# All four full blocks of the next group's maps contracted in rounded passes, with half of the products made a group earlier

## The chip, the cores and the metric

The kernel runs on one core of one Trainium2 chip. The metric is the device time of one execution in microseconds, the median of a few runs. TensorE is PE in the profile, VectorE is DVE, ScalarE is ACT, GpSimd is POOL, and SyncE is SP, which here only issues transfers.

## The reference

A recommendation tower. For each of 1024 samples, 32 fields are looked up in 32 tables, each a row of 32 numbers. Two layers of pairwise products follow, and a small multilayer perceptron closes:

```python
e = jnp.stack([tbl_f[ids[:, f]] for f in range(32)], axis=1)       # (1024, 32, 32)
x0 = prev = e
for W in (filter_0, filter_1):                                     # (1, 1024, 128), (1, 4096, 128)
    z = jnp.einsum('bhd,bmd->bhmd', x0, prev)                      # products of fields and maps
    z = z.reshape(b, h * m, d)
    cur = jax.nn.relu(jnp.einsum('bpd,pn->bnd', z, W[0]))          # 128 maps
    prev = cur; outs.append(cur)
z = jnp.sum(jnp.concatenate(outs, axis=1), axis=-1)                # (1024, 256)
h = relu(concat([z, dense_ctx]) @ W_top1 + b_top1)
h = relu(h @ W_top2 + b_top2)
y = h @ W_top3
```

## The kernel before

The work is cut into 64 groups. A group is 128 samples by 4 of the 32 positions of a row, so 512 columns. Within it, the first layer's maps are 128 by 512, and the second layer is made from them.

**The second layer of group G** is the bulk. For each of the 4 tiles of 128 columns (samples) and each of 8 fills of 4 fields, `fill` (L845) multiplies the maps by the second filter into a PSUM bank of 512 columns. Full precision is had from three passes in the rounded type fp32r, which PE takes in one pass each: low part of the maps by high part of the filter (L849), high by low (L850), high by high (L851). The group runs in 8 steps. A step has four fills: two into the s banks, which ACT scales by the fields into `scaled` (L521, eight 128x128 instructions), and two into the v banks, which DVE scales and adds in a chain (L701, eight 128x128 instructions). There are 2 s banks, so PE's fill of a step waits for ACT's scaling of the step before (L860), and 4 v banks, so PE's fill waits for DVE's chain of two steps before (L863). A duo is four steps. When DVE and ACT are through with a duo, POOL folds its `scaled` half in three halving additions (L384) and one into `total` (L390), then issues two gathers of later table rows (L370). ACT waits with the first step of each duo until the fold of that same half, one group earlier, is done (L511). DVE waits there for ACT's first scalings (L691).

**The first layer of group G+1** is made between the steps of group G. The products of 32 fields by 32 fields, without double ones, are 5 blocks of 128 rows: 4 full and a last one. ACT copies early rows of G+2 (`take_early`), PE transposes them after step 1 (L761), ACT copies the result out after step 2 (`take_turned`, L461), and SP writes it to memory and loads it back in the wanted orders (`spread_group`): once into `repeated` (L340) and five times into `pairs` (L344, L345). `pairs` and `repeated` have two buffers each, by the parity of the group. ACT copies one half of `repeated` into the PSUM bank `spread` (`copy_repeated`, L476), and DVE multiplies all 5 blocks of `pairs` by it in place (`make_pairs`, L642), for 256 columns at a time. The bank holds one half, so the second copy waits for the first product.

The contraction of these blocks with the first filter goes into `maps_sum`. Blocks 0 and 1 are contracted in fp32 (`contract`, L777). Blocks 2 and 3 are contracted in three fp32r passes (`contract_rounded`, L790, L791, L794): ACT rounds the products into `rounded` (`round_pairs`, L485), DVE takes the difference as `rests` (`take_rests`, L648). The last block is held in one pass by its rounded value (`take_last`, L493) and its rest in one tile (L772). From `maps_sum` ACT makes `maps_high` (L467), DVE `maps_low` (L654) and the running sum (L663).

The order is written out by hand with constants such as `PAIRS_AFTER = [0, 2]`: after the instructions of that step of group G, each engine's queue holds the named work for G+1 or G+2. Waits are on counting semaphores. The order before, after the step of the same number:

- step 0: ACT copies half 0 of `repeated` of G+1 and the early rows of G+2, DVE makes half 0 of the products of G+1
- step 1: PE transposes the early rows of G+2
- step 2: ACT copies half 1 of `repeated` of G+1 and the transposed rows of G+2, DVE makes half 1 of the products
- step 3: ACT rounds both halves of blocks 2 and 3 and the last block, DVE takes the rests of blocks 2 to 4
- step 4: PE contracts blocks 0 and 1 in fp32, ACT takes the fields of G+1
- step 5: PE does the rounded passes and the rests of blocks 2 and 3; DVE pools the totals of G-1
- step 6: PE contracts the last block, ACT and DVE split the maps
- step 7: DVE adds the maps to the running sum

## Time and profile before

| | |
|---|---|
| time, median of 3 runs | 1750.13 us (1750.08 to 1750.32) |
| profiled execution, its own time | 1750.55 us |
| its span, first to last instruction | 1748.8 us |
| PE busy | 1697.0 us, 97% |
| DVE busy | 1554.5 us, 89% |
| POOL busy | 1500.4 us, 86% |
| ACT busy | 1363.3 us, 78% |
| granted TensorE clock, mean | 1.00 |

The span is that of one execution taken by the hardware profiler; the execution's own time is 1.7 us more than its span. Busy is the time in which the engine had at least one instruction running; instructions of one engine overlap a little at their ends, so an instruction's start-to-start distance is shorter than its duration. Waits on semaphores aren't counted as busy.

### The profile page before, as it was taken

To read this page: it belongs to the slowest core of one execution; us is meant where nothing else is said; L and a number is where in the kernel's file an instruction comes from. 1 tells how busy PE (TensorE), PEld (TensorE's weight loads), DVE (VectorE), ACT (ScalarE), POOL (GpSimd) and SP (SyncE) were. 2 spreads that over 40 slices of the span, in tenths; PEclk is the share of its full clock that TensorE was granted. 3 is DMA by queue.
4 is the path that set the end of the run, shared out by engine and by line. 5 is a ranking of instruction groups with operands and counts; after the bars stand their busy time and mean duration, and the time that the engine had idled before them with its cause. 6 is when DMAs were issued, how large, how long until landed. Compare 5 with 4: busy or idle time off the path is not lost.

```text
span 1748.8 us, 35120 instructions
## 1 busy us (share of the span) xinstructions
PE 1697.0 (97%) x7037; PEld 1310.8 (75%) x7037; DVE 1554.5 (89%) x4780; ACT 1363.3 (78%) x4706; POOL 1500.4 (86%) x791
## 2 busy tenths in 40 slices
PE   0899999999999999999999999999999999999999
PEld 0577777777777777777777777777777777777774
DVE  3689999999999999999999999999999999999983
ACT  2487888887888888888788888888878878888884
POOL 7498999989989899998998999989899887777774
PEclk9999999999999999999999999999999999999999
DMA  4212212221221221221122122122122212212200
GB/s 101 86 45 79 80 52 70 80 67 55 80 81 43 79 80 45 78 80 61 61 80 73 50 81 81 44 78 80 53 69 80 70 52 78 78 42 75 78 1 1
DMA packets 87283, 115.80 MB, mean 66 GB/s; under 512 B 15752, under 2 KB 37576, under 8 KB 87257
## 3 DMA queue, kind: packets, MB, share of 16 engines
q1 hardware_dynamic: 78777, 110.80, 19.8%
q0 software_dynamic: 8192, 4.21, 1.6%
q10 hardware_dynamic: 288, 0.52, 0.1%
q14 instruction: 20, 0.16, 0.0%
q8 instruction: 6, 0.10, 0.0%
HBM read 107.22 MB, written 8.26 MB: 66 GB/s over the span
## 4 chain that ended last, share of the span: by engine, by line
PE 97%; SPq 2%; DMA 0%; DVE 0%; issue 0%; ACT 0%
PE inner L851 27%; PE inner L849 27%; PE inner L850 27%; PE maps_sum L777 6%; PE maps_sum L790 2%; PE maps_sum L794 2%; PE maps_sum L791 2%; SPq L252 1%; PE maps_sum L772 1%; PE inner L919 1%; PE inner L831 1%; PE inner L912 0%; PE inner L907 0%; PE maps_sum L761 0%; SPq L257 0%; DMA dense_in<-in_dense_ctx 0%
## 5 line engine op out<-in xcount | busy, mean ns | idle before, releaser
L521 ACT ACTIVATE scaled<-inner,fields 128x128 f32<-128x128 f32 x4096 | 1113.8, 383 | 279.8 <-PE inner L851 255.8
L384 POOL TENSOR_TENSOR scaled<-scaled 128x2048 f32<-128x2048 f32 (+2 forms) x384 | 1149.4, 2993 | 144.1 <-DVE scaled L701 121.2
L701 DVE SCALAR_TENSOR_TENSOR scaled<-inner,fields,scaled 128x128 f32<-128x128 f32 x4096 | 1129.8, 341 | 115.1 <-PE inner L851 82.4
L849 PE MATMUL inner<-filter_high,maps_low 128*128 128x512 f32 x2048 | 839.4, 410 | 1.4 <-DVE maps_low L654 1.4
L851 PE MATMUL inner<-filter_high,maps_high 128*128 128x512 f32 x2048 | 809.1, 395 | 0.0
L850 PE MATMUL inner<-filter_low,maps_high 128*128 128x512 f32 x2048 | 807.4, 394 | 0.0
L849 PEld LDWEIGHTS inner<-filter_high,maps_low 128*128 128x128 f32 x2048 | 385.8, 188 | 113.5 <-issue 24.2
L850 PEld LDWEIGHTS inner<-filter_low,maps_high 128*128 128x128 f32 x2048 | 386.4, 189 | 97.9 <-issue 15.0
L851 PEld LDWEIGHTS inner<-filter_high,maps_high 128*128 128x128 f32 x2048 | 385.3, 188 | 90.5
L370 POOL DMA_INDIRECT embedded<-in_tbl,ids_all x256 | 246.2, 962 | 70.0 <-issue 48.2
L642 DVE TENSOR_TENSOR pairs<-pairs,spread 128x1280 f32<-128x1280 f32 x126 | 186.6, 1481 | 0.2 <-issue 0.2
L777 PE MATMUL maps_sum<-pairs,filter_sum 128*128 128x512 f32 x260 | 122.1, 592 | 0.0
L648 DVE TENSOR_TENSOR rests<-pairs,rounded 128x1536 fp32r<-128x1536 f32 (+1 forms) x64 | 110.6, 1728 | 0.8 <-ACT rounded L493 0.8
L390 POOL TENSOR_TENSOR total<-scaled 128x256 f32<-128x256 f32 x128 | 94.7, 740 | 10.0
L485 ACT ACTIVATE rounded<-pairs 128x512 fp32r<-128x512 f32 x126 | 82.8, 657 | 20.3 <-DVE pairs L642 20.3
L777 PEld LDWEIGHTS maps_sum<-pairs,filter_sum 128*128 128x128 f32 x260 | 49.2, 189 | 37.4 <-issue 31.2
L476 ACT ACTIVATE spread<-repeated 128x256 f32<-128x256 f32 x126 | 55.3, 439 | 0.0
L676 DVE SCALAR_TENSOR_TENSOR spread<-total,spread 128x128 f32<-128x128 f32 x192 | 54.3, 283 | 0.1
L790 PE MATMUL maps_sum<-rounded,filter_low 128*128 128x512 f32 x126 | 49.7, 394 | 0.0
L791 PE MATMUL maps_sum<-rounded,filter_high 128*128 128x512 f32 x126 | 49.4, 392 | 0.0
L493 ACT ACTIVATE rounded<-pairs,last_mask 128x512 fp32r<-128x512 f32 x64 | 45.3, 709 | 2.8 <-DVE pairs L631 2.8
L467 ACT ACTIVATE maps_high<-maps_sum 128x512 fp32r<-128x512 f32 x64 | 38.3, 599 | 10.4 <-PE maps_sum L772 1.3
(84 smaller groups left out, 507.4 us busy)
## 6 DMA issues: line engine op xcount, KB each, us to landing
pairs<-wrapped_fields SPq DMA_DIRECT2D x313, 256.0 KB, 4.5
repeated<-wrapped_fields SPq DMA_DIRECT2D x63, 256.0 KB
wrapped_fields<-early_t SPq DMA_DIRECT2D x126, 64.0 KB
embedded<-in_tbl,ids_all POOLq DMA_INDIRECT x256
top<-in_W_top SPq DMA_DIRECT2D x2, 256.0 KB, 3.1
top<-in_W_top SPq DMA_DIRECT2D x1, 512.0 KB, 5.0
pairs<-wrapped_fields ACTq DMA_DIRECT2D x2, 256.0 KB, 4.9
ids_all<-in_ids SPq DMA_DIRECT2D x1, 112.0 KB, 2.3
```

What stands on the lines that cost most here:

```text
L370: pool.indirect_dma_start(embedded[:, f, bt * WIDTH:(bt + 1) * WIDTH], None, tables[f][:, :], bass.IndirectOffsetOnAxis(ap=ids_all[:, bt, ...
L384: nc.gpsimd.tensor_tensor(tiles[:, :, 0:width], tiles[:, :, 0:width], tiles[:, :, width:2 * width], ALU.add).then_inc(folded, 1)
L390: nc.gpsimd.tensor_tensor(here, tiles[:, :, 0:MAPS], tiles[:, :, MAPS:2 * MAPS], ALU.add).then_inc(folded, 1)
L521: last = nc.scalar.activation(scaled[:, duo, a, at:at + MAPS], s_banks[a][:, c * MAPS:(c + 1) * MAPS], ACT.Copy, scale=fields[:, par, j, i ...
L642: nc.vector.tensor_tensor(blocks, blocks, again, ALU.mult).then_inc(pairs_ready, 1)
L648: nc.vector.tensor_tensor(rests[:, first - ROUNDED:, :], pairs[:, par, first:, :], rounded[:, first - ROUNDED:, :].bitcast(fp32), ALU.subt ...
L701: nc.vector.scalar_tensor_tensor(out=acc, in0=v_banks[step % 2 * 2 + a][:, c * MAPS:(c + 1) * MAPS], scalar=fields[:, par, duo * 2 + a, h: ...
L777: nc.tensor.matmul(maps_sum[:, :], filter0_sum[:, t, :], pairs[:, par, t, :], start=(t == 0), stop=False).then_inc(block_contracted, 1)
L790: nc.tensor.matmul(maps_sum[:, :], filter0_low[:, at, :], rounded[:, at, :], start=(t == 0), stop=False)
L849: nc.tensor.matmul(y[:, :], low, filter1_high[:, cols], start=True, stop=False)
L850: nc.tensor.matmul(y[:, :], high, filter1_low[:, cols], start=False, stop=False)
L851: nc.tensor.matmul(y[:, :], high, filter1_high[:, cols], start=False, stop=True).then_inc(inner_ready, 1)
```

## The change

All four full blocks are now contracted in the three fp32r passes (`ROUNDED = 0`), so `rounded` and `rests` hold five blocks instead of three, and `filter0_high` and `filter0_low` four instead of two. The eight rounded passes are issued after step 4, the four rest passes after step 5. The first half of the products of G+2 is made after step 7 of group G (for group 1 still after step 0 of group 0), the second half of those of G+1 after step 1. ACT rounds in three instructions: half 0 of blocks 0 and 1 after step 1 (128x512), half 0 of blocks 2 and 3 after step 2 (128x512), half 1 of all four after step 3 (128x1024). DVE takes all rests, 128x2560, in one instruction after step 3. To make room, the sums of the first filter and the start's `twice` lie in the memory of `total`.

```diff
-PAIRS_AFTER = [0, 2]
-ROUNDED = 2
-FULL_AFTER, HIGH_AFTER, RESTS_AFTER, LAST_CONTRACT_AFTER = 4, 5, 5, 6
-REPEAT_AFTER = [0, 2]
-LAST_COPIES, ROUND_AFTER, REST_AFTER = 3, 3, 3
+FIRST_HALF_AFTER, SECOND_HALF_AFTER = 7, 1
+ROUNDED = 0
+FULL_AFTER, HIGH_AFTER, RESTS_AFTER, LAST_CONTRACT_AFTER = 4, 4, 5, 6
+REPEAT_FIRST_AFTER, REPEAT_SECOND_AFTER = 7, 1
+LAST_COPIES, LAST_AFTER, REST_AFTER = 3, 3, 3
+ROUNDS = [(1, 0, slice(0, FULL // 2)), (2, 0, slice(FULL // 2, FULL)), (3, 1, slice(0, FULL))]
...
-            def round_pairs(G, par, half):
+            def round_pairs(G, par, half, blocks):
                 act.wait_ge(pairs_ready, (G - 1) * 2 + BLOCKS + half + 1)
-                if half == 0:
-                    act.wait_ge(block_contracted, G * BLOCKS)
+                act.wait_ge(block_contracted, G * BLOCKS)
                 cols = slice(half * HALF, (half + 1) * HALF)
-                nc.scalar.activation(rounded[:, 0:FULL - ROUNDED, cols], pairs[:, par, ROUNDED:FULL, cols],
+                nc.scalar.activation(rounded[:, blocks, cols], pairs[:, par, blocks, cols],
                                      ACT.Copy).then_inc(pairs_rounded, 1)
...
-                    for half in range(2):
-                        if more1 and step == REPEAT_AFTER[half]:
-                            copy_repeated(G + 1, 1 - par, half)
+                    if more2 and step == REPEAT_FIRST_AFTER:
+                        copy_repeated(G + 2, par, 0)
+                    if not positive(G) and step == 0:
+                        copy_repeated(G + 1, 1 - par, 0)
+                    if more1 and step == REPEAT_SECOND_AFTER:
+                        copy_repeated(G + 1, 1 - par, 1)
...
-                    if more1 and step == ROUND_AFTER:
-                        round_pairs(G + 1, 1 - par, 0)
-                        round_pairs(G + 1, 1 - par, 1)
+                    for at, half, blocks in ROUNDS:
+                        if more1 and step == at:
+                            round_pairs(G + 1, 1 - par, half, blocks)
+                    if more1 and step == LAST_AFTER:
                         take_last(G + 1, 1 - par)
...
-                    dve.wait_ge(pairs_rounded, G * 2)
+                    dve.wait_ge(pairs_rounded, G * len(ROUNDS))
...
-                    for half in range(2):
-                        if more1 and step == PAIRS_AFTER[half]:
-                            make_pairs(G + 1, 1 - par, half)
+                    if not positive(G) and step == 0:
+                        make_pairs(G + 1, 1 - par, 0)
+                    if more1 and step == SECOND_HALF_AFTER:
+                        make_pairs(G + 1, 1 - par, 1)
...
+                    if more2 and step == FIRST_HALF_AFTER:
+                        make_pairs(G + 2, par, 0)
```

## Rows read from the trace of the kernel before

**Rows 1.** The page: busy time of each engine, and the chain by engine.

```profile
PE 1697.0 (97%) x7037; PEld 1310.8 (75%) x7037; DVE 1554.5 (89%) x4780; ACT 1363.3 (78%) x4706; POOL 1500.4 (86%) x791
...
PE 97%; SPq 2%; DMA 0%; DVE 0%; issue 0%; ACT 0%
```

**Rows 2.** The chain in order of time: start us, us, what.

```profile
82.17 1.72 PE maps_sum L777 x4
...
1628.88 1.72 PE maps_sum L777 x4
```

**Rows 3.** PE's timeline, steps 1 to 3 of a group: start, us, instruction.

```profile
1001.36 0.40 PE L851 MATMUL inner<-filter_high,maps_high 128*128 128x512 f32 x1
...
1001.94 0.39 PE L850 MATMUL inner<-filter_low,maps_high 128*128 128x512 f32 x1
...
1004.72 0.40 PE L850 MATMUL inner<-filter_low,maps_high 128*128 128x512 f32 x1
```

**Rows 4.** ACT's timeline: first group, then steps 2 and 3 of the same group.

```profile
74.53 2.18 ACT L521 ACTIVATE scaled<-inner,fields 128x128 f32<-128x128 f32 x8 [0.72 <-PE inner L851]
...
1002.60 2.18 ACT L521 ACTIVATE scaled<-inner,fields 128x128 f32<-128x128 f32 x8 [0.72 <-PE inner L851]
1004.62 0.44 ACT L476 ACTIVATE spread<-repeated 128x256 f32<-128x256 f32 x1
1004.92 0.33 ACT L461 ACTIVATE early_t<-maps_sum 128x128 f32<-128x128 f32 x1
1005.39 2.18 ACT L521 ACTIVATE scaled<-inner,fields 128x128 f32<-128x128 f32 x8
...
1008.44 0.63 ACT L485 ACTIVATE rounded<-pairs 128x512 fp32r<-128x512 f32 x1 [0.35 <-DVE pairs L642]
1008.97 0.71 ACT L493 ACTIVATE rounded<-pairs,last_mask 128x512 fp32r<-128x512 f32 x1
```

**Rows 5.** SP's timeline: the last load of that group.

```profile
1010.46 0.60 SPq L345 DMA_DIRECT2D pairs<-wrapped_fields  x1
```

**Rows 6.** The view of the tile `pairs`: landings of all its loads.

```profile
DMA to landing us min/median/max: 3.2/4.5/6.4
```

**Rows 7.** DVE's timeline: first group, four groups earlier, then the same group.

```profile
73.50 1.49 DVE L642 TENSOR_TENSOR pairs<-pairs,spread 128x1280 f32<-128x1280 f32 x1 [0.21 <-issue]
...
907.26 1.74 DVE L648 TENSOR_TENSOR rests<-pairs,rounded 128x1536 fp32r<-128x1536 f32 x1
...
998.12 0.68 DVE L663 SCALAR_TENSOR_TENSOR pooled_wide<-maps_sum,pooled_wide 128x512 f32 x1
999.25 2.16 DVE L701 SCALAR_TENSOR_TENSOR scaled<-inner,fields,scaled 128x128 f32<-128x128 f32 x8 [0.45 <-ACT scaled L521]
1001.39 1.49 DVE L642 TENSOR_TENSOR pairs<-pairs,spread 128x1280 f32<-128x1280 f32 x1
1002.79 4.22 DVE L701 SCALAR_TENSOR_TENSOR scaled<-inner,fields,scaled 128x128 f32<-128x128 f32 x16
...
1010.40 1.74 DVE L648 TENSOR_TENSOR rests<-pairs,rounded 128x1536 fp32r<-128x1536 f32 x1
```

**Rows 8.** POOL's timeline, the same two groups; 5.71 and 6.01 are single instructions.

```profile
906.74 0.94 POOL L370 DMA_INDIRECT embedded<-in_tbl,ids_all  x1 [0.30 <-issue]
907.78 5.71 POOL L384 TENSOR_TENSOR scaled<-scaled 128x2048 f32<-128x2048 f32 x1
...
998.35 8.46 POOL L384 TENSOR_TENSOR scaled<-scaled 128x2048 f32<-128x2048 f32 x3 [0.51 <-DVE scaled L701]
...
1009.05 0.94 POOL L370 DMA_INDIRECT embedded<-in_tbl,ids_all  x1 [0.30 <-issue]
1010.62 6.01 POOL L384 TENSOR_TENSOR scaled<-scaled 128x2048 f32<-128x2048 f32 x1 [0.62 <-DVE scaled L701]
...
1020.57 0.74 POOL L390 TENSOR_TENSOR total<-scaled 128x256 f32<-128x256 f32 x1
...
1022.73 0.94 POOL L370 DMA_INDIRECT embedded<-in_tbl,ids_all  x1 [0.30 <-issue]
```

More of the change, by code:

```diff
@@ L107, in dlrm_tower @@
         identity = sb("identity", [P, P])
-        filter0_sum = sb("filter0_sum", [P, BLOCKS, MAPS])
         filter1_full = sb("filter1_full", [P, FIELDS * MAPS])
@@ L122, in dlrm_tower @@
         early_t = sb("early_t", [P, P])
-        twice = sb("twice", [P, TILES, 2 * FIELDS])
         repeated = sb("repeated", [P, 2, COLS])
@@ L144, in dlrm_tower @@
         total = sb("total", [P, 2, COLS])
+        no_total = total[:, :, :].rearrange("p a c -> p (a c)")
+        filter0_sum = no_total[:, 0:BLOCKS * MAPS].rearrange("p (t n) -> p t n", t=BLOCKS)
+        twice = no_total[:, BLOCKS * MAPS:BLOCKS * MAPS + TILES * 2 * FIELDS].rearrange("p (j f) -> p j f", j=TILES)
         pooled0_wide = sb("pooled0_wide", [P, BATCH_TILES * COLS])
@@ L788, in contract_rounded @@
                             pe.wait_ge(turned_copied, turned_before(G))
-                        pe.wait_ge(pairs_rounded, G * 2)
+                        pe.wait_ge(pairs_rounded, G * len(ROUNDS))
                         nc.tensor.matmul(maps_sum[:, :], filter0_low[:, at, :], rounded[:, at, :], start=(t == 0), stop=False)
```

## The prediction

> **What bounds the kernel now.** I read the page's busy shares and chain first [rows 1]. PE is busy 97% of the span and carries 97% of the chain that ended last, at a granted clock of 1.00, with the fills (L849 to L851) and the contractions of the next group's maps (L772 to L794) on it. So the time is PE's time, until another engine makes it wait; DVE (89%), POOL (86%) and ACT (78%) are near enough for that to be the real question. The chain in order of time [rows 2] gives the beat: from the first appearance of L777 to the one 60 groups later is 1546.71 us, 25.78 a group. It also prices what goes: the two fp32 contractions of a group (four pieces) take 1.72 us, 0.86 each.
>
> PE's timeline [rows 3] gives the slot of one fp32r matmul: L850 of step 2 to L850 of step 3 is 12 slots in 2.78 us, and two slots with the transpose between them take 0.58, so the transpose adds 0.12. A group is 96 fill slots, 7 contraction slots, 0.12 and 1.72; from 25.78 the slot is (25.78 - 1.84) / 103 = 0.2324 us. Step 2 begins at 1001.94 - 0.23 = 1001.71, so this group begins at T = 996.03 and the next at 1021.81. Times below are after T.
>
> **The saving on PE.** Removed: 1.72. Added: six fp32r passes, 6 x 0.2324 = 1.39. The rounded blocks' high passes come after step 4, where the fp32 pair stood, their rests after step 5. A group becomes 96 + 13 slots + 0.12 = 25.45 us, 0.33 less. It happens in 63 groups (group 0's own maps keep the fp32 path): 63 x 0.326 = 20.5 us. New step starts: 0, 2.79, 5.69, 8.48, 11.27, 15.92, 19.64, 22.66, then 25.45.
>
> **ACT, step by step.** ACT has no room for a late fill. PE reuses a fill bank one step later, and the eight scalings take 2.18 us, 2.02 to the next instruction's start [rows 4]. They start 0.89 after the step does (1002.60 against 1001.71). The fills of step 2 end 1004.78, and PE reloads the second of those two banks at about 1004.95: 0.17 or less in hand. In steps without a contraction behind them, ACT must therefore finish within PE's step. Start to start a copy of the repeated half costs 0.30, a 128x512 rounding 0.53 (0.63 long; I take 0.54), the last block 0.71 at most; the turned copy is 0.13 shorter than its 0.33, by the copy ahead of it (0.44 long, 0.30 apart), so 0.20. A 128x1024 rounding is not in the trace. From 256 elements (0.44) to 512 (0.63) is 0.19, so at least 0.63 + 2 x 0.19 = 1.01, and at most two whole roundings, 1.26; I take 1.09, nearer the slope, 0.97 start to start.
> Step 1: 2.02 + 0.30 + 0.54 = 2.86, against 2.90 to the next ready fill. Step 2: 2.02 + 0.20 + 0.54 = 2.76 against 2.79. Step 3: 2.02 + 0.97 + 0.62 = 3.6, 0.8 late into step 4; before, it was 1.4 late there (1009.6 against 1008.16), because the second rounding waited for DVE, and PE's work after step 4 covered it. That cover grows from 1.72 to 8 x 0.2324 = 1.86. Step 7: 2.02 + 0.30 against 2.79. So nothing reaches PE, but with 0.03 to 0.04 in steps 1 and 2. If the cost is not hidden, the upper end is no overlap at all: step 1 2.18 + 0.44 + 0.63 = 3.25, step 2 2.18 + 0.33 + 0.63 = 3.14, 0.70 us a group. I take 0 to 0.05, nearest the measured spacings, and 0.5 us in all.
> [...]
>
> **The transfers.** Half 0 of the products now needs its loads at the end of the group in which they are issued. The last of them is issued at 1010.46 and takes 0.60, T + 15.0; landing takes at most 6.4, so T + 21.4 [rows 5, 6]. ACT's copy wants the repeated tile at 22.66 + 0.89 + 2.02 = 25.6 and DVE the rest later. Four us to spare: cost 0. SP's queue keeps its order, and nothing is queued there behind a new wait.
>
> **DVE.** Its costs start to start [rows 7]: eight chain instructions 2.07 (sixteen in 4.22, less 0.08 of overlap), half a product 1.40 (1001.39 to 1002.79), the maps' pooling 0.60 (0.68 long). The 2560-element rests are new. From 1280 elements (1.49 and the like) to 1536 (1.74) is 0.25 to 0.27, about 1.03 ns an element, so 1.74 + 1.05 = 2.80; bounds 2.74 (at 0.98 ns) and 2.93 (at a product's whole 1.49 / 1280 = 1.16 ns). DVE ended step 7's chain at 998.12, T + 2.09. Now: pooling to 2.69, half 0 to 4.09, step 0 to 6.16, step 1 to 8.23, half 1 to 9.63 (ACT's copy is ready at 6.1), step 2 to 11.70, step 3 to 13.77, rests to 16.5, step 4 to 18.6. Before, step 0 started at 3.22 after waiting for ACT, so the new order spends 0.87 there. PE refills a DVE bank two steps later: step 0's must be free by 5.69 + 1.16 = 6.85 (0.7 in hand), step 2's by 12.4 (0.7), step 4's by 20.8. PE wants the rests by 18.5. From step 5 on DVE waits for PE as now, and the maps' low half is as late after PE as now. Its busy time grows from 1554.5 [rows 1] by 63 x 1.05 to 1620.7 of some 1730, 94%: full, not over.
>
> **POOL, and whom it holds.** Beside the products a three-step fold takes 8.46, beside the rests it is longer [rows 8]: its first instruction took 6.01 when it started 0.22 behind the rests and 5.71 when 0.52 behind; both end 4.49 after the rests end (1016.63 - 1012.14; 913.49 - 909.00). So POOL stands still while DVE runs an instruction with two SBUF inputs, whenever it wanted to start. The rests thus cost POOL as much as themselves: 11.64 for the second duo's fold and gathers (998.35 to 1009.99), 13.05 for the first's (1010.62 to 1023.67), 24.69 now; with 1.05 more 25.74, over the new 25.45. But a start inside the shadow costs nothing. New rests end 16.57; the fold and total 9.17 later, 25.74 (1021.31 - 1012.14); ACT's step 0 wants it at 26.34, 0.6 in hand (1.4 now). Gathers end 2.36 later, 28.10, next T + 2.65; the second duo's fold starts there instead of at 2.32, is done at 12.0, ahead of ACT's step 4 (13.0), and its gathers end 14.4, inside the shadow that runs to 16.57. Cost 0, as long as gathers can run beside the rests: one at 906.74 ran 0.42 us beside the rests of 907.26 and took 0.94, as the others [rows 7, 8]. If they can't, the 25.74 stands in the 52 groups that gather.
> SBUF — State Buffer in the Trainium skill (Who interferes with whom) has this as a lock that the first comer holds for its whole instruction. The trace agrees for the order rests first; the other order is a rival below.
>
> **The start.** In group 0 half 0 is still made in step 0, 73.50 to 74.99 [rows 7]. ACT's copy of half 1, now after step 1, must wait for it: 75.0 instead of about 73.7 [rows 4], then 0.30 and a rounding 0.54, so step 2's fills begin at 75.9 instead of 74.53. They end 78.1, where PE wanted the second bank at 76.9: 1.2 us, once. Bounds 0.7 and 1.9. Splitting all of filter 0 lengthens two instructions near 39 us by 0.2 each, while PE waits for dense data until 46 us: 0.
>
> **Sum.** The profiled execution: span 1748.8 - 20.5 + 1.2 + 0.5 = 1730.0; its own time was 1750.55, 0.4 over the median, so the median 1750.13 becomes 1731.3.
>
> **Rivals.**
> ACT slips: the 0.03 in hand isn't there and each overrun in steps 1 and 2 reaches PE. From 0.33 us a group it eats all; at no overlap 0.70 x 63 = 44 us, 1775. For it: no slack; against: the measured spacings. A small slip, 0.1 a group, gives 1737.
> POOL becomes the bound: gathers held by the rests. 52 x (25.78 - 25.74) + 11 x 0.33 = 5.7 less, with the start 1746. Against it, the gather above.
> The lock flips (the other side): the rests wait for ACT's rounded last block. It is ready at 8.48 + 0.89 + 2.02 + 0.97 + 0.71 = 13.07, DVE ends step 3's chain at 13.77. If ACT is over 0.7 later, POOL's fold, released by the same chain, starts first. If DVE then stands still for POOL's instruction as POOL now does for DVE's, it waits 4.5 us: the rests end at 21.1 where PE wants them at 18.5, +2.6 x 63 = 164 us, about 1895. The Trainium skill's lock, named above, says just this of an instruction that comes second. Against it: now 0.7 in hand too (1009.68, 1010.40), and POOL's gathers run until 14.4.
> The saving is absent because PE isn't helped: fp32 costs 0.86 and three passes 0.70 by rows, so only if a rounded pass costs 0.29; nothing speaks for it.
>
> **Chances.** The sum 0.70 (own range 1729 to 1735); small ACT slip 0.12 (1735 to 1746); POOL bound 0.07 (1744 to 1750); ACT slip above 0.33 a group 0.06; lock 0.05. The range 1729 to 1744 leaves out the last three and a little of the second. Changes under 0.2%, 3.5 us, can hardly be told from none. Faster 0.84, same 0.05, slower 0.11.
>
> **What would show it.** L777 only eight records in the first group's maps; 12 contraction slots and then a period of 25.45; ACT's fills of steps 2 and 3 starting 0.89 behind PE's steps; rests of 2.80; POOL's first fold some 6.6 us long, ending 4.49 behind the rests; gathers at 0.94 beside them. Wrong if fills wait on ACT, if rests wait on POOL, or if ACT waits on POOL at step 0.

## The result: 1788.37 us, slower by 2.2%

The changed kernel took 1788.37 us (median of four, 1787.91 to 1788.95), the kernel before 1750.11 (1749.38 to 1750.32) beside it: a ratio of 1.0219, 95% interval 1.0203 to 1.0235. The forecast was 1731.3, in 1729 to 1744. It missed by 57 us and on the wrong side, and none of its rivals is the main part of what happened. The profiled execution has a span of 1786.6 us at a granted clock of 0.999, so TensorE's clock has no part in it.

The page of the changed kernel answers to [rows 1]: busy time by engine, the queue that carries the engines' own instructions (packets, MB, share of 16 DMA engines), and the chain by engine.

```profile
PE 1696.5 (95%) x7163; PEld 1326.4 (74%) x7163; DVE 1604.9 (90%) x4780; ACT 1406.2 (79%) x4769; POOL 1565.4 (88%) x791
...
q14 instruction: 165, 1.35, 0.3%
...
PE 81%; issue 9%; DVE 5%; SPq 2%; POOL 2%; DVEq 1%; ACT 0%; DMA 0%; ACTq 0%; POOLq 0%
```

The same queue on the page of the kernel before:

```profile
q14 instruction: 20, 0.16, 0.0%
```

Two lines tell the story to a reader who looks for them. The chain, 97% PE before, is 81% PE, and its second part is "issue", time in which an engine waited for nothing that the profile shows: 9% of 1786.6 is 161 us. (That is not the loss itself: some 90 us of it are the 27 long pieces shown next, the rest is hundredths between DVE's instructions.) And 165 packets of instructions came in where 20 did.

The chain in order of time (start, us, what) shows one piece of "issue" that stands out. It comes back in every second group.

```profile
1021.98 3.23 issue
```

DVE's timeline at that place (start, us, instruction, in brackets the idle time before it and what ended it) answers to [rows 7]:

```profile
1007.15 2.82 DVE L655 TENSOR_TENSOR rests<-pairs,rounded 128x2560 fp32r<-128x2560 f32 x1
...
1021.13 0.68 DVE L670 SCALAR_TENSOR_TENSOR pooled_wide<-maps_sum,pooled_wide 128x512 f32 x1
1021.81 1.49 DVE L649 TENSOR_TENSOR pairs<-pairs,spread 128x1280 f32<-128x1280 f32 x1
1025.45 4.22 DVE L708 SCALAR_TENSOR_TENSOR scaled<-inner,fields,scaled 128x128 f32<-128x128 f32 x16 [2.15 <-PE inner L861]
...
1048.80 1.48 DVE L649 TENSOR_TENSOR pairs<-pairs,spread 128x1280 f32<-128x1280 f32 x1
1050.20 4.23 DVE L708 SCALAR_TENSOR_TENSOR scaled<-inner,fields,scaled 128x128 f32<-128x128 f32 x16
```

DVE does nothing from 1023.30 to 1025.45. The view puts it down to PE, but in the next group the same chain follows the same product at once (1048.80, then 1050.20), 4.0 us after PE begins the group instead of 6.4, so PE's fill was not what was missing. What stands at this place in the code is the end of the loop over pairs of groups. The record of DVE's branch is followed up to 3.6 us later by the first instruction of the loop's next turn (916.10 to 919.65, two pairs of groups earlier; 3.30 in the median of 29 turns); in the kernel before the same two records are 0.29 us apart (894.93 to 895.22). The product at 1021.81 is issued just ahead of the branch and hides 1.4 us of that.

PE's timeline (answers to [rows 3]) and PE's waits (line, what for: us in all, times, longest) show the price:

```profile
1012.27 1.09 PE L804 MATMUL maps_sum<-rests,filter_high 128*128 128x512 f32 x4
...
1027.66 0.50 PE L859 MATMUL inner<-filter_high,maps_low 128*128 128x512 f32 x1 [1.10 <-DVE scaled L708]
...
1039.38 1.10 PE L804 MATMUL maps_sum<-rests,filter_high 128*128 128x512 f32 x4
```

```profile
PE inner L859 <- DVE scaled L708: 33.8, 28, 1.4
PE inner L859 <- ACT scaled L524: 4.8, 3, 3.3
```

From the rests' passes of one group to those of the next is 27.11 us here, and 25.6 in the group after. Over the whole run:

```
start to start of the four rests' passes, us     one group   the next   first of them at
kernel before (the fp32 pair, L777)                25.77       25.79        62.38*
changed kernel                                     27.1        25.6         86.61
e4 and e5 (no stop, few gathers)                   25.4        25.4        97.14, 86.39
* of group 0's maps; the next is at 82.01
```

27.1 + 25.6 is 52.7 for two groups, against 51.56 before and 50.9 forecast. The stop comes 29 times, so that is 33 us lost against before; one group of 30.68 in place of 25.6 (gather 113, at the end of this document) makes up the rest of the 38. The start has no part in them: PE begins group 1 at 93.34 here and at 93.69 in the kernel before.

POOL's timeline answers to [rows 8], and shows a second step of the prediction broken:

```profile
1006.23 0.96 POOL L374 DMA_INDIRECT embedded<-in_tbl,ids_all  x1
1007.50 3.29 POOL L374 DMA_INDIRECT embedded<-in_tbl,ids_all  x1 [0.31 <-DVE scaled L708]
1010.81 8.50 POOL L388 TENSOR_TENSOR scaled<-scaled 128x2048 f32<-128x2048 f32 x3
```

The gather that starts at 1007.50, 0.35 after the rests (1007.15 to 1009.97, above), takes 3.29 us instead of 0.94, and ends 0.82 behind them.

### The profile page after: what moved, and what is told of

Same layout as the page of the kernel before. It is cut to its first block, busy times and chain, and to the rows that moved or that the text cites. A ratio compares the mean times of both kernels' runs of the same rounds, so it can differ in the third digit from the quotient of the medians.

```text
span 1786.6 us, 35531 instructions
## 1 busy us (share of the span) xinstructions
PE 1696.5 (95%) x7163; PEld 1326.4 (74%) x7163; DVE 1604.9 (90%) x4780; ACT 1406.2 (79%) x4769; POOL 1565.4 (88%) x791
## 4 chain that ended last, share of the span: by engine, by line
PE 81%; issue 9%; DVE 5%; SPq 2%; POOL 2%; DVEq 1%; ACT 0%; DMA 0%; ACTq 0%; POOLq 0%
PE inner L859 23%; PE inner L861 22%; PE inner L860 22%; DVE scaled L708 4%; PE maps_sum L804 3%; PE maps_sum L801 3%; PE maps_sum L800 3%; POOL scaled L388 1%; SPq L256 1%; PE maps_sum L782 1%; PE inner L929 1%; PE inner L841 1%; PE inner L922 0%; PE inner L917 0%; ACT scaled L524 0%
## 5 line engine op out<-in xcount | busy, mean ns | idle before, releaser
L859 PE MATMUL inner<-filter_high,maps_low 128*128 128x512 f32 x2048 | 823.1, 402 | 40.9 <-DVE scaled L708 33.8
L374 POOL DMA_INDIRECT embedded<-in_tbl,ids_all x256 | 298.3, 1165 | 69.2 <-issue 31.9
L655 DVE TENSOR_TENSOR rests<-pairs,rounded 128x2560 fp32r<-128x2560 f32 (+1 forms) x64 | 179.2, 2800 | 0.8 <-ACT rounded L496 0.8
L488 ACT ACTIVATE rounded<-pairs 128x512 fp32r<-128x512 f32 x189 | 156.9, 830 | 0.0
L801 PE MATMUL maps_sum<-rounded,filter_high 128*128 128x512 f32 x252 | 99.0, 393 | 0.0
L800 PE MATMUL maps_sum<-rounded,filter_low 128*128 128x512 f32 x252 | 99.0, 393 | 0.0
L804 PE MATMUL maps_sum<-rests,filter_high 128*128 128x512 f32 x252 | 69.0, 395 | 0.0
L804 PEld LDWEIGHTS maps_sum<-rests,filter_high 128*128 128x128 f32 x252 | 47.3, 188 | 11.4
L800 PEld LDWEIGHTS maps_sum<-rounded,filter_low 128*128 128x128 f32 x252 | 47.3, 188 | 11.1
L801 PEld LDWEIGHTS maps_sum<-rounded,filter_high 128*128 128x128 f32 x252 | 47.3, 188 | 10.7
```

The source lines that it names most:

```text
L374: pool.indirect_dma_start(embedded[:, f, bt * WIDTH:(bt + 1) * WIDTH], None, tables[f][:, :], bass.IndirectOffsetOnAxis(ap=ids_all[:, bt, ...
L655: nc.vector.tensor_tensor(rests[:, first - ROUNDED:, :], pairs[:, par, first:, :], rounded[:, first - ROUNDED:, :].bitcast(fp32), ALU.subt ...
L800: nc.tensor.matmul(maps_sum[:, :], filter0_low[:, at, :], rounded[:, at, :], start=(t == 0), stop=False)
L801: nc.tensor.matmul(maps_sum[:, :], filter0_high[:, at, :], rounded[:, at, :], start=False, stop=False)
L804: nc.tensor.matmul(maps_sum[:, :], filter0_high[:, at, :], rests[:, at, :], start=False, stop=False).then_inc(block_contracted, 1)
L859: nc.tensor.matmul(y[:, :], low, filter1_high[:, cols], start=True, stop=False)
```

## The experiments

Each time is a median beside runs of the kernel before on the same chip, the ratio is to those, with its 95% interval. "Place" in the table is a row of one-column DVE writes into a spare tile ahead of the group loop, which moves the loop in DVE's code and does nothing else.

```
run                        edit                                          us       ratio
e1  after, place 96                                                   1750.20   1.0002 [0.9992, 1.0011]
e2  before, place 8                                                   1797.10   1.0270 [1.0252, 1.0287]
e7  before, place 96                                                  1750.22   1.0001 [0.9992, 1.0010]
e11 after, place 60                                                   1772.74   1.0131 [1.0112, 1.0149]
e13 after, place 130                                                  1785.94   1.0199 [1.0182, 1.0216]
e14 after, place 84                                                   1749.93   0.9997 [0.9987, 1.0007]
e3  after, no gathers in the groups                                   1791.09   1.0237 [1.0220, 1.0254]
e4  after, place 96, no gathers in the groups                         1740.00   0.9945 [0.9929, 0.9962]
e5  after, place 96, 32 gathers in all                                1728.92   0.9883 [0.9868, 0.9898]
e6  after, place 96, gathers 3 and 1                                  1762.78   1.0078 [1.0064, 1.0092]
e8  after, place 96, rests a step later                               1845.68   1.0553 [1.0536, 1.0569]
e9  e6, pooled folds at the end                                       1742.25   0.9956 [0.9943, 0.9970]
e10 after, place 96, pooled folds at the end                          1736.01   0.9917 [0.9902, 0.9933]
e12 e9 with place 1                                                   1795.10   1.0255 [1.0239, 1.0270]
```

### The place of the loop in DVE's code: e1, e2, e7

```diff
+            for n in range(96):          # e2: 8, on the kernel before; e7: 96, on the kernel before
+                nc.vector.memset(spare[:, n:n + 1], 0.0)
             dve.wait_ge(filter0_loaded, 16 * PAIR_LOADS)
```

> The changed kernel with 96 tiny memsets of a spare tile in DVE's queue while it waits for the first filter's loads (before its loop), nothing else. Theory F (code fetch): in the trace of the changed kernel DVE's next instruction comes 3.5 us after the loop's branch, once in two groups, with some five 8 KB instruction packets each time; the kernel before shows 0.3 us and none. The loop has the same 338 instructions in both traces and begins 5 instructions later; so it is its place in the code that counts, and 96 instructions more move it to another place. Expected: no gap at the branch, instruction packets near 40 instead of 184, time 1731 to 1752 (what is left above 1731 is POOL's held gather). Theory G (gathers held by the rests are all of the loss): padding does nothing, 1788. Theory A (ACT slips): 1788 too.

> The kernel before with 8 tiny memsets ahead of DVE's loop. Theory F: the loop moves by 8 instructions, past the place where the changed kernel has it (5), and the refetch appears here too: 3.5 us between the branch and the next instruction, 2.3 us more than the 1.2 that DVE has there now; with 1.4 in hand at step 2 PE loses about 0.9 in each of 30 turns, 1777. If theory F is wrong: 1750.

> Control: the kernel before with the 96 memsets. Theory F (it is the place of DVE's loop in the code that costs): 96 further lies in a good place again, as for the changed kernel, so 1750 as without them. If the memsets themselves or any shift cost: over 1755. With the run of 8 it tells a place from a shift.

e1 took 1750.20: 96 instructions more, 38 us less than the changed kernel. e2 took 1797.10: eight instructions more, 47 us more than the kernel before, where 1777 was expected. (The 184 and 40 packets of e1's expectation take in those ahead of the span and those of the other queue, which the page's q14 line leaves out.) The instruction queue and the chain of e2:

```profile
q14 instruction: 165, 1.35, 0.2%
...
PE 84%; issue 6%; DVE 6%; SPq 2%; POOL 1%; DVEq 1%; ACT 0%; DMA 0%; ACTq 0%; POOLq 0%
```

and the queue of e1:

```profile
q14 instruction: 21, 0.17, 0.0%
```

e7 shows that the added instructions themselves cost nothing that can be measured (1.0001). So the kernel before was near the edge of the same fault: its loop needs only to begin a few instructions later. The changed one begins 5 later (DVE has 236 records ahead of the loop before, 241 after, and 338 in the loop in both), and that is what the 38 us hang on. In a good place both kernels take the same time (e7 1750.22, e1 1750.20): the change as it stands gains nothing.

The records of the instruction packets say why. In the changed kernel the same five packets of 8 KB come in on every turn of the loop:

```
after DVE's branch, us      0.45   1.0    3.9    15.1   33.2      (third turn at 330.98 us)
DVE's instruction of the turn  1     1      7      81    211
kernel before, same turn     no packet
```

The last two are 130 instructions apart, so a packet holds about 128. DVE asks for the next one as it crosses into a new one. The loop of 338 instructions therefore begins some 47 behind the head of a packet (128 - 81) and, with 47 + 338 = 385, just touches a fourth; five instructions earlier it fits in three (3 x 128 = 384). With three nothing is fetched again, with four all is.

### The rule of place: e11, e13, e14

```diff
-            for n in range(96):
+            for n in range(60):          # e13: 130; e14: 84
```

> The changed kernel with 60 memsets instead of 96. If any large shift of DVE's loop helps: 1750. If the place counts in blocks of 8 KB (128 instructions, as the packets are sized), then a loop of 338 fits into 3 blocks only when it begins in the first 46 of one; the kernel before does, the changed one is 5 beyond, 96 more brings it back and 60 more doesn't: 1788, with some 160 packets of instructions.

> The changed kernel with 130 one-column DVE instructions ahead of its group loop; nothing else differs, and all is computed. In the trace of the changed kernel DVE fetches a packet of 8 KB when it is 81 instructions past the branch and again at 211, 130 apart, so a packet is taken to hold about 128 instructions, and the loop (338) to begin some 47 behind the head of one: it then touches four packets' worth; the kernel before, 5 earlier, touches three. Theory A (packets of 128 instructions, refetched when the loop touches four of them): 130 more move the loop by one packet and 2, so it touches four again: about 1788 us, some 165 packets, DVE stopped 3.2 us once in two groups. Theory B (what counts is a piece of 256 instructions, of which the loop must not touch three): 130 more put the loop where 256 leaves it 177 instructions behind the head or 49 behind it, according to which half it was in; by the runs so far (0 good, 5, 8 and 65 bad, 96 and 101 good) only the whole range from 83 to 256 can be good, so 135 is good: about 1750 us and some 21 packets.

> The changed kernel with 84 one-column DVE instructions ahead of its group loop; nothing else differs. Theory A (the loop touches three packets' worth of 128 instructions from a start between 0 and 45 behind a packet's head): 46 to 50 and 84 is 130 to 134, 2 to 6 behind the next head: three packets' worth, about 1750 us, some 21 packets. Theory B (256) also has 1750 here. That place matters in another way than by packets (any distance over some 90 is good, or only 96): 1770 to 1788 us and some 165 packets.

e14 took 1749.93 with 21 packets and e13 1785.94 with

```profile
q14 instruction: 166, 1.36, 0.2%
```

So a loop 130 instructions further on has the fault again (e13), and the near edge lies somewhere from 66 to 89, as the rule of 128 has it (e14). Pieces of 256 are refuted by e13: the same 135 instructions behind the place of before would have been good. The places, counted from the kernel before: 0 good; 5, 6 (e12), 7 (e3), 8 and 65 bad; 89, 101 (and 96 on the kernel before) good; 135 bad. By the rule a loop of 338 fits three packets from 47 starts in 128. That it is packets of 128 that count is the simplest rule that fits all these places and the packets' size, not a thing measured to the instruction: e12 and e3 move the loop by 1 and 2 and their packets come in at the same numbers, 81 and 211, so the 47 is known to a few instructions only, and no other length of loop was run.

e11 was to be like the one or the other, and was neither: 166 packets, but 1772.74 us. Its DVE timeline:

```profile
908.97 1.47 DVE L652 TENSOR_TENSOR pairs<-pairs,spread 128x1280 f32<-128x1280 f32 x1
911.82 2.16 DVE L711 SCALAR_TENSOR_TENSOR scaled<-inner,fields,scaled 128x128 f32<-128x128 f32 x8 [1.38 <-PE inner L864]
```

The branch is at 908.80, the product starts 0.17 behind it instead of 0.10 ahead, and the instruction after the product comes 2.78 behind the branch instead of 3.55. The packets of its turns come in at DVE's instructions 28, 154 and 283, again some 128 apart. So 1.38 us are lost instead of 2.15, and PE's wait is 0.7 at most instead of 1.4. It loses 22.5 us to e1 where the changed kernel loses 38.2. That the loop is fetched again goes by the packets that it touches; how long it stops DVE depends on the place too. Why the instructions come sooner in e11 isn't shown.

The Trainium skill, Runtime: NRT & Kernel Launch (Instruction fetch mechanics), says that a taken branch whose target is out of the current window forces a fetch of it before execution goes on. The trace agrees with that, at 3.3 us in the median from the branch to the first instruction of the next turn. It gives a block as 16 KiB, 256 instructions; the packets here are 8 KB, and the place repeats at 128. The measurement decides.

### The gathers: e3, e4, e5

```diff
             for n in range(GROUPS * DUOS):
                 fold_duo(...)
-                first = FIELDS + AHEAD + n * GATHERS
-                for bt, f in rows[first:first + GATHERS]:
-                    gather(bt, f)
```

e3 and e4 gather only the first 48 rows of the table, e5 only the first 32; the tiles of the others hold a constant. e4 and e5 have the loop moved by 96 as well.

> The changed kernel without the 208 gathers inside the groups: the rows of later samples are filled with a constant by two memsets at the start, so the output isn't the reference's. DVE's loop stays at its bad place (2 instructions later still). Theory F: the code fetch alone is left; DVE begins step 0 about 2.2 us late in every other group, 0.7 of it in hand, so 30 x 1.5 = 45 us over 1731: 1776. Theory G: 1731. Both matter: 1776, and the difference to 1788 is what the held gathers cost.

> Both: no gathers inside the groups (constant rows, output isn't the reference's) and DVE's loop moved by 96 instructions. Theories F and G together: nothing is left of either loss, a group takes 25.45 us and the time is 1731. If ACT's steps 1 and 2 overrun (theory A) it stays above: 0.1 us a group makes 1737.

> The changed kernel with DVE's loop moved (95 memsets of a spare tile and one of the rows), only the 32 gathers of the first 128 samples, all other rows a constant, so the output isn't the reference's; the run without gathers before it still waited 27 us for its 48th gather at the start, 21 more than the changed kernel. Theory G says that the changed kernel's schedule reaches the forecast once no gather is held: 25.47 us a group and, without that start, 1731. Rival: a further 9 us of steady loss, 1740 as in the run before.

In e3 and e4 ACT's first groups wait for the 48th gather and the beat starts 11 us later (e4: 97.14 instead of 86.4), which belongs to the edit; e5 has no such wait. So e3's 1791.09, above the changed kernel's 1788.37, says nothing by itself. From PE's start of group 1 to its start of group 63, e3 takes 1627.8 us and the changed kernel 1636.3. Of these 8.6 us, 5 are the one group of 30.68, which e3 doesn't have, and a stop that is 0.1 us shorter in e3 (DVE idle for 2.04 instead of 2.15 in the median) makes another 3 over 29 turns. The held gathers themselves are left with next to nothing: while DVE stops once in two groups, POOL has time for them. The same stretch is 1576.7 in e5, 51 less than in e3, and 1598.2 in the kernel before. The stop alone costs these 51 us, more than was expected (e3 at 1776).

e4 and e5 both run at the period forecast. e4's PE timeline:

```profile
1013.07 1.09 PE L807 MATMUL maps_sum<-rests,filter_high 128*128 128x512 f32 x4
...
1038.54 1.09 PE L807 MATMUL maps_sum<-rests,filter_high 128*128 128x512 f32 x4
```

25.47 us in this group, 25.44 in the mean of 62. e5, with a loop in a good place and nothing for POOL to gather, takes 1728.92 where 1731.3 was forecast for all the work. Its ACT and DVE timelines let every step of the walk be read:

```profile
1009.56 2.18 ACT L523 ACTIVATE scaled<-inner,fields 128x128 f32<-128x128 f32 x8 [0.34 <-PE inner L863]
...
1015.25 2.18 ACT L523 ACTIVATE scaled<-inner,fields 128x128 f32<-128x128 f32 x8
...
1018.05 2.18 ACT L523 ACTIVATE scaled<-inner,fields 128x128 f32<-128x128 f32 x8
1020.07 1.11 ACT L487 ACTIVATE rounded<-pairs 128x1024 fp32r<-128x1024 f32 x1
...
1021.63 2.23 ACT L523 ACTIVATE scaled<-inner,fields 128x128 f32<-128x128 f32 x8
```

```profile
1011.37 1.48 DVE L651 TENSOR_TENSOR pairs<-pairs,spread 128x1280 f32<-128x1280 f32 x1
...
1016.90 1.48 DVE L651 TENSOR_TENSOR pairs<-pairs,spread 128x1280 f32<-128x1280 f32 x1
...
1022.43 2.81 DVE L657 TENSOR_TENSOR rests<-pairs,rounded 128x2560 fp32r<-128x2560 f32 x1
```

With T = 1009.56 - 0.89 = 1008.67, the forecast has the fills of steps 2 and 3 at T + 6.58 = 1015.25 and T + 9.37 = 1018.04, the two products at 1011.36 and 1016.90, the rests at 1022.44. Every one is within 0.01.

So with the place mended (e1), what is left between 1750.20 and e5's 1728.92 lies with the gathers. e1's POOL timeline, and ACT's and PE's at the end of it:

```profile
1321.70 3.37 POOL L375 DMA_INDIRECT embedded<-in_tbl,ids_all  x1
...
1326.33 8.50 POOL L389 TENSOR_TENSOR scaled<-scaled 128x2048 f32<-128x2048 f32 x3
1334.91 0.73 POOL L395 TENSOR_TENSOR total<-scaled 128x256 f32<-128x256 f32 x1
```

```profile
1335.94 2.17 ACT L525 ACTIVATE scaled<-inner,fields 128x128 f32<-128x128 f32 x8 [2.16 <-POOL total L395]
```

```profile
1337.13 0.50 PE L862 MATMUL inner<-filter_high,maps_low 128*128 128x512 f32 x1 [0.95 <-ACT scaled L525]
```

Read from the top: a gather held by the rests, the second gather and the fold behind it, ACT's step 0 waiting for the total, PE waiting for ACT's fill. In e1 38 gathers are longer than 1.5 us, from the one at 286.66 on. They do not weigh alike: of the 21 us over e5, 13 are in five groups of 26.8 to 32.4 us (the one above takes 26.97), and the other gathers share 8.

That a gather behind the rests is held could have been read before the change. In the kernel before two of the 256 gathers stand so. POOL's timeline, then DVE's:

```profile
521.56 1.52 POOL L370 DMA_INDIRECT embedded<-in_tbl,ids_all  x1 [0.30 <-issue]
...
1242.28 2.61 POOL L370 DMA_INDIRECT embedded<-in_tbl,ids_all  x1 [0.31 <-issue]
```

```profile
520.51 1.75 DVE L648 TENSOR_TENSOR rests<-pairs,rounded 128x1536 fp32r<-128x1536 f32 x1
...
1242.32 1.75 DVE L648 TENSOR_TENSOR rests<-pairs,rounded 128x1536 fp32r<-128x1536 f32 x1
```

Both gathers end 0.8 behind the rests, at 523.08 against 522.26 and at 1244.89 against 1244.07, and the second had started 0.04 us ahead of them.

### What pushes the gathers into the rests: e6, e9, e10, e12

```diff
# e6: three gathers after the first duo's fold, one after the second's
-                first = FIELDS + AHEAD + n * GATHERS
-                for bt, f in rows[first:first + GATHERS]:
+                first = FIELDS + AHEAD + n // 2 * (2 * GATHERS) + n % 2 * 3
+                for bt, f in rows[first:first + (3, 1)[n % 2]]:
# e10: the folds of pooled0_wide, in e1 one after every eighth group, moved behind the last gathers
+POOLED_AT = [2 * g for g in (53, 54, 55, 56, 57, 58, 60, 63)]
-                if left == 1:
-                    fold_pooled(bt)
+                if n in POOLED_AT:
+                    fold_pooled(POOLED_AT.index(n))
# e9: both; e12: both, with 1 instruction ahead of the loop instead of 96
```

All of them compute everything.

> Everything computed: the changed kernel, DVE's loop moved by 96 instructions, and the four gathers of a group issued three after the first duo's fold and one after the second's, instead of two and two. The one gather should start about 0.4 us ahead of the rests. Theory G (a gather is held only if it starts beside the rests, one that started earlier is not): it takes 0.95, POOL's first fold starts in the rests' shadow, the group is 25.47 and the time 1731. If a gather that starts 0.4 ahead is held too: about 1750, as with padding alone. If the three gathers after the first duo make the second duo's fold too late for ACT's step 4: some tenths a group, 1740 to 1760.

> Everything computed: as the run with gathers three and one (1762.8, but 25.45 us in most of its groups), and POOL's two additions that fold pooled0 of 128 samples (1.2 us, once in 8 groups, ahead of the second duo's fold) put off to groups 53 to 63, where POOL has no gathers left. In the run before these 1.2 us pushed the fold's last addition beside the rests, where it took 3.4 us and ACT waited 4.4 us, once in 8 groups. If that is the whole of what is left, the time is 1729 to 1731, faster than both kernels. If another stall stands behind it: 1735 or more.

> DVE's loop moved and the pooled0 additions put off, gathers two and two as in the changed kernel. What the held gather costs by itself in every group with gathers: the fold behind it starts 0.8 us after the rests' end, ACT's step 0 comes 0.3 to 0.4 us late, 52 x 0.4 = 20 us over the run without it: 1748 to 1750. If the once-in-8 hitch was most of the loss with padding alone: 1735.

> The run with gathers and pooled0 additions moved, but one memset instead of 96, so that DVE's loop stays in its bad place. Everything else is then as in the best version: the refetch alone, 3.2 to 3.5 us at every second group of DVE, of which 0.7 is in hand and some was hidden before: 30 x 1.5 to 1.9 us above 1730, 1775 to 1787.

e6 keeps every gather clear of the rests, and none is longer than 1.5 us. Its period is 25.45 in seven groups of eight and 30.05 in the eighth, six times, and 31.40 once more (from gather 226 on, below), so it is slower than e1. POOL and then ACT in the eighth:

```profile
690.81 0.75 POOL L402 TENSOR_TENSOR pooled_wide<-pooled_wide 128x256 f32<-128x256 f32 x1
691.65 0.46 POOL L405 TENSOR_TENSOR pooled_wide<-pooled_wide 128x128 f32<-128x128 f32 x1
692.06 8.51 POOL L389 TENSOR_TENSOR scaled<-scaled 128x2048 f32<-128x2048 f32 x3
700.65 3.37 POOL L395 TENSOR_TENSOR total<-scaled 128x256 f32<-128x256 f32 x1
```

```profile
704.40 1.92 ACT L525 ACTIVATE scaled<-inner,fields 128x128 f32<-128x128 f32 x7 [4.41 <-POOL total L395]
```

The two small folds take 1.2 us and push the fold behind them so far that its last instruction (the total, 0.74 otherwise) starts 0.03 behind the rests (700.62, 2.82) and stands still until they end. The same 1.2 us, ahead of a gather instead of a total, is what started e1's held gathers. e10 puts those folds off and leaves the gathers as they are: 1736.01 us. Its POOL timeline early and late:

```profile
1002.88 0.94 POOL L376 DMA_INDIRECT embedded<-in_tbl,ids_all  x1 [0.31 <-issue]
1003.84 10.54 POOL L390 TENSOR_TENSOR scaled<-scaled 128x2048 f32<-128x2048 f32 x3
1014.46 0.74 POOL L396 TENSOR_TENSOR total<-scaled 128x256 f32<-128x256 f32 x1
...
1258.35 3.08 POOL L376 DMA_INDIRECT embedded<-in_tbl,ids_all  x1 [0.30 <-issue]
```

and DVE's:

```profile
1003.22 2.81 DVE L658 TENSOR_TENSOR rests<-pairs,rounded 128x2560 fp32r<-128x2560 f32 x1
...
1257.80 2.81 DVE L658 TENSOR_TENSOR rests<-pairs,rounded 128x2560 fp32r<-128x2560 f32 x1
```

At 1002.88 the gather is 0.34 ahead of the rests and takes 0.94; at 1258.35 it is 0.55 behind and takes 3.08. I had expected 1748 to 1750 of e10, with a held gather in every group as in e1, and 1735 if the pooled folds were most of the loss. It is the second: the gathers fall 0.3 us on the good side of the rests until a single disturbance (gather 226, below) pushes them over at 1233 us; after it 8 are held, and every second period is 25.9 instead of 25.45. e9, expected at 1729 to 1731, came at 1742.25: its periods are 25.44 but for two, of 31.25 and 31.98. The first, in POOL's timeline:

```profile
505.34 0.95 POOL L376 DMA_INDIRECT embedded<-in_tbl,ids_all  x1 [3.26 <-issue]
```

A gather starts 3.26 us late without a cause in the profile, and the last halving of the fold behind it then lands beside the rests (514.78, 3.72 us instead of 1.30; the rests at 514.47), so the total comes late as in e6 (ACT waits 5.76, PE 4.03). e12, the same without the place, was expected at 1787 at most and took 1795.10. It loses 52.9 us to e9: with POOL's troubles out of the way the stop at the branch costs more than the 38.2 between the changed kernel and e1, because e1 has 21 us of its own to lose to the gathers.

e10 is the fastest version that does all the work: 0.8% below the kernel before and 2.9% below the changed one. The kernel before wasn't run with its pooled folds put off, so the 0.8% is that of the change and this edit together. Of its 1735.2 us of span, 8.4 are over e5's 1726.8: 4.8 for the one long period (30.27) and 8 held gathers' 0.45 in every second group, 1.8, as the largest parts.

### The lock from the other side: e8

```diff
-FULL_AFTER, HIGH_AFTER, RESTS_AFTER, LAST_CONTRACT_AFTER = 4, 4, 5, 6
-LAST_COPIES, LAST_AFTER, REST_AFTER = 3, 3, 3
+FULL_AFTER, HIGH_AFTER, RESTS_AFTER, LAST_CONTRACT_AFTER = 4, 4, 6, 6
+LAST_COPIES, LAST_AFTER, REST_AFTER = 3, 3, 4
```

> The changed kernel, DVE's loop moved by 96 instructions, the rests taken after step 4 instead of 3 and contracted after step 6 instead of 5. POOL's first fold (4.6 us for its first instruction) is then running when DVE's instruction with two SBUF inputs comes. If the second comer waits for the first's whole instruction (the lock that my rival priced): the rests' record starts some 2 us late or lasts 5 us, DVE falls behind, 1800 to 1900. If DVE goes first whenever it comes, POOL's fold is 7.3 us and DVE's rests 2.8: no gather is held, 1731 to 1745.

DVE, then POOL in e8:

```profile
1009.75 2.16 DVE L711 SCALAR_TENSOR_TENSOR scaled<-inner,fields,scaled 128x128 f32<-128x128 f32 x8 [1.79 <-ACT scaled L525]
1011.83 3.63 DVE L658 TENSOR_TENSOR rests<-pairs,rounded 128x2560 fp32r<-128x2560 f32 x1
```

```profile
1008.12 10.97 POOL L389 TENSOR_TENSOR scaled<-scaled 128x2048 f32<-128x2048 f32 x3
```

Here POOL's fold is running first. The rests take 3.63 us instead of 2.80: 0.83 until POOL's first instruction (4.6 us, to about 12.7) is over, and then their own 2.80. So the wait goes both ways, by who comes first, as SBUF — State Buffer in the Trainium skill (Who interferes with whom) has it. The kernel as a whole took 1845.68 us, with a period of 27.27: PE waits 99.7 us in 64 groups for the maps' low half, which the later rests hold up. That is the price of the place, more than of the lock.

## Why the prediction was wrong, by its steps

- **The code itself was left out: the step that made the time wrong.** The sum has no term for it: that the loop's branch costs 0.29 us was taken as given. It costs 3.3 in the median once the loop touches a fourth packet, which 5 more instructions ahead of it do. This term, put at nothing, is 38.2 us between the changed kernel and e1 and 52.9 between e12 and e9, and turns a gain into the loss. Nothing in the rows that were read for the sum speaks of it; the page of before had the line (20 packets of instructions), but not that it stood at the edge.
- **The saving on PE: right.** Forecast 25.45 a group; e4 25.44 in the mean, e5 25.43, and 25.41 to 25.48 in undisturbed groups of e6, e9 and e10.
- **ACT: right.** The 0.03 us in steps 1 and 2 were there: fills within 0.01 of the walk. The 1024-element rounding, bounded at 1.01 to 1.26 and taken at 1.09, is 1.11.
- **Transfers and DVE's walk: right.** PE waits for no load but that of the dense data before the groups. The rests, not in the trace of before, were taken at 2.80 and are 2.81 to 2.82; DVE starts them at T + 13.76 against 13.77.
- **POOL's fold behind the rests: right where no gather is held.** Forecast: the total done 9.17 behind the end of the rests. e10: 1015.20 - 1006.03 = 9.17.
- **The gathers at cost 0: the step that failed in the part that was forecast.** The row of before that carried it (906.74, 0.42 us beside the rests, 0.94 long, [rows 7, 8]) shows a gather that had started before the rests. One that starts behind them is held until they are over and 0.8 more: 3.29 us in the changed kernel, 3.37 in e1, 3.08 in e10. The order decided, and the row had only one order. It costs next to nothing in the changed kernel, where DVE's stop hides it (e3). In e1 the held gathers and the folds that start them cost 14 us (against e10). This is the mechanism of the rival "POOL becomes the bound", forecast at 1746 with a chance of 0.07; with the loop in a good place it came, at 1750. That the two numbers are near is in part luck: the rival had 25.74 in each of 52 groups, and in e1 13 of the 21 us are in five long groups. The trace of before had the other order too, in two of its 256 gathers (520.51 and 1242.32, above), and the prediction makes no use of them.
- **The folds of the pooled maps were left out of POOL's walk.** 1.2 us once in eight groups, over the 0.6 in hand at step 0. They are what pushes the gathers behind the rests in e1 (the fold of the maps at 274.67 to 275.96, the first held gather at 286.66), and a total in e6.
- **The start: right.** ACT's fills of step 2 in group 0 start 7.01 behind those of step 0 (67.77, 74.78) instead of 5.62 ([rows 4] has 74.53, step 0's were at 68.91). PE's longest wait for them is 0.53 us (75.96), but steps 2 and 3 both come out longer than before (3.55 and 3.23 instead of 2.86 and 2.80), and group 0 takes 26.65 us where the next takes 25.41: 1.2, as forecast (0.9 in e5 and e10).
- **The range and the chances.** With the place mended, e5, which leaves out most gathers, gives 1728.9, the lower end of the range, and e10, with all the work and the pooled folds put off, 1736.0, inside it. The change as it stands, with only the place mended, is at 1750.2, outside it (e1). A range from rows of timing could not reach 1788; a chance for "the loop is fetched again" would have had to stand beside it.

## What to carry to other kernels

When a change adds or removes instructions ahead of or in a loop, read the count of instruction packets on the page before and after, and look for "issue" behind the branch: a loop that is fetched again on every turn shows it at once. If it is, move the loop by some instructions before any other cause is looked for, and time both versions of a change at a good place. And when two engines exclude each other, a row shows the cost for its own order of arrival only: ask what comes a few tenths of a microsecond later, and what once in eight groups makes it so.

## What the runs showed of the hardware that was not expected

- DVE's loop of 338 instructions runs without new instruction packets from some places in its code and is fetched again on every turn from others: 5 packets of 8 KB a turn, 2.8 (e11) to 3.3 us in the median from the branch to the first instruction of the next turn instead of 0.3, and 22 to 53 us in 1750 by what else hides it. Ten places agree with the rule that it is held if it touches three packets of 128 instructions and not if it touches four; 130 instructions further on the fault is back (e13).
- An indirect gather that GpSimd starts beside a VectorE instruction with two SBUF inputs is held until 0.82 behind its end: 2.7 to 3.7 us beside rests of 2.8, instead of 0.95. In all runs every gather that started behind the rests, and the four that started 0.04 to 0.07 us ahead of them, were held so; those that started 0.09 or more ahead took their usual 0.94 to 0.97.
- Two gathers of 256 are late in every run that issues all of them (counted from 0). Gather 113 starts 3.1 to 3.3 us after the one ahead of it has ended instead of 0.3, in the kernel before too (509.86). Gather 226 starts 1.37 after the total ahead of it instead of 0.15 where two gathers follow each duo, and 3.1 to 3.3 after the gather ahead of it where three and one do (e6, e9, e12). What they wait for the profile doesn't name, and no run was made for it. What a late gather costs is what lands beside the rests behind it (a fold's part, a total or the next gather): nothing in the kernel before, 5 to 7 us in one or two groups of the changed schedule.
